# GpSimd folds the subtraction of exponentials for two tiles of a step's later pair instead of one

### What is the reference?

```python
h = layernorm(x) * (1 + ca) + sa
# attention, each head
scores = q @ k.T / sqrt(8), causal
vals, idx = top_k(scores, 32)           # per query
attn = softmax(scores kept only at idx)  # others -inf
x = x + ga * ((attn @ v) @ Wo.T + bo)
# experts
h = layernorm(x) * (1 + cb) + sb
s = softmax(h @ gate_w.T); top 2 of s + gate_b, weights from s
y = sum_e w_e * (silu((h @ w1_e + b1_e) * (h @ w3_e + b3_e)) @ w2_e + b2_e)
x = x + gb * (y + shared expert)
```

### What does the change do?

The tuple of tiles for which GpSimd subtracts gains tile 2. In steps 5 to 14 GpSimd has one subtraction more per step, and TensorE leaves out the WORK matmuls of tile 2 and waits for GpSimd's count before it transposes E1 of that tile. Semaphore counts follow from `kept_count`.

```diff
-KEPT = (3,)
+KEPT = (2, 3)


 def pool_keeps(s, k):
```

### What does the profiler show before the change?

One profiled execution on the slowest core, in us unless ns is written; L12 is line 12 of the kernel. 1 busy time (PEld: TensorE's weight loads), 2 busy tenths in 40 slices (PEclk: granted clock), 3 DMA queues, 4 the chain that ended last, 5 costly groups with the idle time before them and its releaser, 6 DMA issues. The chain is left out here.

```text
span 240.0 us, 5568 instructions; the slowest of 8 cores (236.7 to 240.0 us)
## 1 busy us (share of the span) xinstructions
PE 218.1 (91%) x1642; PEld 193.4 (81%) x1642; DVE 213.2 (89%) x867; ACT 163.4 (68%) x515; POOL 130.7 (54%) x259
## 2 busy tenths in 40 slices
PE   7998999899979999999997998979997898897996
PEld 6986787789758888797877886977896897896895
DVE  3589999999999999999999999999999999603684
ACT  2346887767756995877875979766744788554471
POOL 3821999954403766253973666873703686548100
PEclk9999999999999999999999999999998899999999
DMA  4792000000000000000000000000000000000000
GB/s 117 171 290 80 1 1 3 1 4 1 0 0 3 1 3 1 3 0 0 1 4 0 4 11 0 4 0 0 4 0 0 15 1 0 3 0 1 3 11 11
DMA packets 3635, 4.53 MB, mean 19 GB/s; under 512 B 643, under 2 KB 3213, under 8 KB 3606
## 3 DMA queue, kind: packets, MB, share of 16 engines
q1 hardware_dynamic: 3174, 3.87, 5.9%
q10 hardware_dynamic: 432, 0.31, 0.5%
HBM read 3.92 MB, written 0.26 MB: 17 GB/s over the span
## 5 line engine op out<-in xcount | busy, mean ns | idle before, releaser
L572 DVE MATCH_REPLACE8 WORK<-TOPV,WORK 128x48 f32<-128x48 f32 (+29 forms) x180 | 76.5, 432 | 0.0
L564 DVE MAX8 TOPV<-WORK 128x8 f32<-128x48 f32 (+29 forms) x180 | 70.8, 436 | 0.0
L1071 PE MATMUL pO<-VX,PT 128*128 128x128 f32 x320 | 46.6, 278 | 0.7
L1028 PE MATMUL pS<-KT,QB 128*128 128x128 f32 (+24 forms) x116 | 40.2, 428 | 4.7 <-ACT S L800 3.4
L1071 PEld LDWEIGHTS pO<-VX,PT 128*128 128x128 f32 x320 | 40.9, 192 | 2.0 <-ACT PT L835 1.9
L1059 PE MATMUL pT<-minus_ident,WORK 128*128 128x128 f32 x252 | 37.2, 279 | 1.4 <-ACT WORK L827 1.2
L471 POOL TENSOR_TENSOR rsum<-ORAW,minus_one 128x4 f32<-128x4 f32 x15 | 15.2, 1012 | 40.4 <-ACT ORAW L840 40.4
L491 POOL TENSOR_TENSOR fu<-fa,fc 128x128 f32<-128x128 f32 x39 | 17.9, 458 | 31.6 <-ACT fc L902 26.7
L1059 PEld LDWEIGHTS pT<-minus_ident,WORK 128*128 128x128 f32 x252 | 32.4, 193 | 3.2 <-ACT WORK L827 2.9
L835 ACT ACTIVATE PT<-pT 128x128 f32<-128x128 f32 (+3 forms) x64 | 27.9, 437 | 10.1 <-PE pT L1059 8.8
L800 ACT ACTIVATE S<-pS 128x80 f32<-128x80 f32 (+29 forms) x58 | 23.4, 404 | 12.7 <-PE pS L1029 12.7
(11 more groups left out here) (175 smaller groups left out, 452.0 us busy)
## 6 DMA issues: line engine op xcount, KB each, us to landing
w_w<-in_w SPq DMA_DIRECT2D x3, 832.0 KB
w_wmod_cols<-in_wmod_cols ACTq DMA_DIRECT2D x2, 128.0 KB, 4.0
xres<-in_x SPq DMA_DIRECT2D x4, 64.0 KB, 2.9
out<-osum SPq DMA_DIRECT2D x4, 64.0 KB, 1.5
xin<-in_x SPq DMA_DIRECT2D x1, 192.0 KB, 5.0
w_wmod_rows<-in_wmod_rows SPq DMA_DIRECT2D x1, 128.0 KB
xin<-in_x SPq DMA_DIRECT2D x1, 64.0 KB, 2.7
w_ident<-in_ident SPq DMA_DIRECT2D x1, 64.0 KB, 3.3
```

The lines of the kernel that those rows point to most:

```text
L564: dve.max(TOPV[:, slot, k, 8 * r:8 * r + 8], src[:, slot, k, 0:n]).then_inc(s["search"], 1)
L572: dve.match_replace(out=WORK[:, slot, k, 0:n], in_to_replace=TOPV[:, slot, k, 8 * r:8 * r + 8], in_values=src[:, slot, k, 0:n], imm_value= ...
L1028: pe.matmul(bank[:, 0:wide], QB[:, j, :, :], KT[:, g, 0:wide], start=True, stop=False)
L1071: ins = pe.matmul(pO[:, VW * k:VW * k + VW], PT[:, H % 2, P * c:P * c + P], VX[:, c, k % NG, :], start=c == 0, stop=c == blocks - 1)
```

### What were the times without the change?

| | |
|---|---|
| median of 3 runs | 241.0 us (240.46 to 242.37) |
| the profiled execution: span of its slowest core | 240.0 us |
| spans of the 8 cores in it | 236.7 to 240.0 us |
| mean granted TensorE clock of the cores | 0.993 on two cores, 1.000 on six |
| TensorE busy | 218.1 us (91%) |
| VectorE busy | 213.2 us (89%) |
| ScalarE busy | 163.4 us (68%) |
| GpSimd busy | 130.7 us (54%) |

### Faster or slower?

Run time went up by 1.1%.

The change made the kernel slower. Five runs of it have a median of 244.07 us (243.97 to 244.86), and five of the kernel before, among them the three known earlier, 242.36 us; the ratio is 1.011 (95% interval 1.007 to 1.015). On a second chip the ratio was again 1.011 (1.007 to 1.015), with medians of 244.05 and 242.08 us. The medians themselves differ by less, 0.7 and 0.8%. The kernel before has two kinds of runs. Over 37 further runs of it, on two chips, the 9 in which no core's mean clock was under 0.999 took 240.63 to 241.28 us (median 241.02), and the other 28 had a median of 242.26. Two more runs, one of the kernel before (262.02 us) and one of an experiment (249.23 us), fell into a slower state in which the clock of cores of one die was far lower, and are left out of all medians and counts here. The 241.0 us of the first three runs was near the first kind.

The account below looks back on a forecast made before the run. The prediction took VectorE's search as the bound, busy 15.00 of 15 us in both late stretches. Its terms summed to 0, give or take 0.5 us, giving 241.0 us, range 239.7 to 242.9 us.

Parts of the forecast that it names:

- The size of what moved: Steps 5 to 14: 30 WORK blocks, about 8 us, leave TensorE; GpSimd gains ten subtractions, under 12.2 us in all.
- Both lie beside the search; on the path that sets the end I count 0: Steps 5 to 14: TensorE's saving and GpSimd's added subtractions run beside VectorE's search and change the end by 0.
- a slowed search: Search beside the added subtractions: a busier GpSimd slows it, ten times 0.05 us, 0.5 us; no chance of its own.
- That after the search GpSimd's delay is swallowed, as TensorE is tied to the search there again: Junction to the tail: TensorE's waits of 0.47 and 0.99 us swallow time saved and GpSimd's delay, up to such a wait.
- The strongest way to the other side: Last step: idler TensorE's lost clock or a wait for later GpSimd, 3 us, 244 us; slower by over 1%, chance 0.15.
- The base: Whole kernel: 241.0 us from the first three runs, to which the forecast added a sum of 0.

### Why was the prediction wrong?

The forecast was no change, 241.0 us, in a range of 239.7 to 242.9; 244.07 us was measured, 1.1% above the kernel before by the ratio.

**The main cause.** The forecast put two costs at nothing. GpSimd's ten added subtractions cost 1.2 us on every core: 0.5 us in the search of step 14, where one of them holds up a VectorE instruction, and 0.7 us after the last search, where another makes GpSimd late for the experts' work. And the 30 blocks of matmuls taken from TensorE make its granted clock fall to half at 181 to 191 us on more cores, which costs such a core 1.3 to 1.5 us, and the slowest core sets the time. TensorE feeds the experts' work of the last steps there. In the profiles five of eight cores had such a fall with the change and two before; a second profile of the change, of its quickest run, had it on one. In the timed runs 31 of 72 core executions of the change had a mean clock of 0.986 or less, which in both profiles of it came with such a fall; of the kernel before at most 49 of 296 had one. With the blocks replaced by spare matmuls, and all else as in the change, no such fall was left in the profile, and the kernel took 242.24 us beside 244.05 for the change on the same chip: 1.8 us.

The kernel before, when no clock fell, took 241.02 us; 241.02 and 1.2 make the 242.2 of the filled kernel, and 1.8 more make 244.0. But the kernel before loses 1.1 us of its own to such falls in most runs. So of the 2.0 us between the medians on that chip 1.2 are GpSimd's and the other 0.8 go with the matmuls taken off, mainly by falls that came more often than before. Each half of the change alone measured 0.2%: with TensorE's half alone (242.38 us) most runs lose to a fall what most runs of before lose too, and with GpSimd's half alone (242.38 us) the 1.2 us are there but the clock hardly falls, on 5 of 80 core executions. Why it falls less there than before is open.

**The size of what moved: right.** About 8 us off TensorE (8.2 measured) and under 12.2 us more on GpSimd (17.6 us of subtractions after, 9.0 before: 8.6).

**"Both lie beside the search; on the path that sets the end I count 0": wrong.** The forecast took VectorE's search as the pace and GpSimd's and TensorE's work as free beside it. The runs showed 0.5 us in the search. VectorE was rightly named as the pace of the search, and its search instructions did not slow down. But VectorE also runs the normalisation of finished chunks between them, and one such instruction in step 14, a tensor_scalar, stood under GpSimd's second subtraction and took 0.83 us, not 0.33. With GpSimd's added subtractions alone it took 0.87, with TensorE's matmuls left out alone 0.32, and 0.34 when moved one search instruction later in the whole change. The prediction priced a slowed search at 0.5 us as a rival, spread over ten search instructions; that the size came out the same, 0.5 us, is luck, as it is one other instruction and not the search's.

**That after the search GpSimd's delay is swallowed, as TensorE is tied to the search there again: wrong.** TensorE's wait for ScalarE's exponential at 203.2 us was read as a wait for the search. That search had ended at 198.03 us, and ScalarE began the exponential only at 202.45: it was itself late, behind the experts' work, which runs on a chain through GpSimd. GpSimd had only 0.68 us of slack before it, and the added subtraction takes 1.15. The runs showed 0.7 us. With all of the change but the one subtraction at the head of step 15 (and its matmuls left on TensorE) the stretch after the last search went back from 31.4 to 30.7 us.

**The strongest way to the other side: near to what happened.** The prediction named a clock lost to idleness, and a wait for the later GpSimd, carried into the last step, at 3 us and 244 us, and gave all slower outcomes over 1% a chance of 0.15. That 244 us was hit is in part luck: the 3 us were not added up from rows, a fall costs its core 1.4 us, and 0.5 us of the loss are in the search of step 14. The profile of before showed a clock of 0.89 in that very stretch (175 to 190 us) on its slowest core, where the six cores of mean clock 1.000 had spans 1 to 3.3 us shorter; that was the place to price the loss of matmuls.

**The base.** The forecast started from 241.0, the middle of three runs. 28 of 37 further runs of the kernel before had a lowered clock on some core and a median of 242.26; about 1 us of the miss of 3.1 us is that.

### What carries over to other kernels?

A wait on an engine is a tie to the bottleneck only if that engine was itself waiting for it; if it was late from its own queue, work added to what feeds the queue goes straight to the end. Before matmuls are taken off TensorE, look at the granted clock of each core in the stretch around them: where it already falls on some cores, as it did here on two of eight, what is taken off may have to be given back as spare work. On eight cores the slowest one sets the time, so a fall that comes more often costs even though it costs each core no more, and two halves of a change that measure 0.2% each can measure 1.1% together (0.8% by the medians).

### What did the runs show of the hardware that was not expected?

GpSimd's tensor_tensor of 128x448 in SBUF held up a VectorE tensor_scalar of 128x128 until it ended (0.83 to 0.95 us on all eight cores, 0.33 alone), and left MAX8 beside it untouched (1.17 us for two, 1.18 before). The small scalar_tensor_tensor of the routing took 0.50 us on one core beside another GpSimd instruction, and 0.22 on a core where they did not meet.

Eight microseconds of matmuls in 240 decided the clock. Its mean was under 0.997 in 1 of 80 core executions of the change with 30 blocks of useless matmuls, and in 29 of 32 without them on the same chip (36 of 40 on another). A fall at about 70 us, which most of those had, cost nothing by itself: with TensorE's half of the change alone all eight cores had it, and no later step was over 0.1 us longer. One at 184 us cost its core 1.4 us.
